# The attention mask written into the score banks by ScalarE, and four smaller moves

**Profile.** How to read it: one execution, slowest core, us unless ns; L and a number is a source line. 1 busy time by engine, 2 the same in 40 slices (tenths; PEclk the granted TensorE clock), 3 DMA queues, 4 the chain that set the end, 5 groups by cost and what they waited for, 6 DMA issues and landing times.

```text
span 572.8 us, 16243 instructions
## 1 busy us (share of the span) xinstructions
PE 519.8 (91%) x5561; PEld 423.7 (74%) x5561; DVE 391.1 (68%) x1204; ACT 335.8 (59%) x776; POOL 226.8 (40%) x419
## 2 busy tenths in 40 slices
PE   7799999899999999999989879888988888889997
PEld 4567877777777677677768557767877787778996
DVE  6567688778788778778866655646655555553875
ACT  4667887677687577677756422415666566653111
POOL 5001013235334424424531526613555555453651
PEclk9999999999999899999988877989999999999999
DMA  6260110320321222231111123776554444435994
GB/s 204 77 186 5 41 39 7 104 87 33 97 86 39 91 86 57 73 107 59 34 69 58 46 103 133 225 243 205 153 151 139 136 146 145 138 100 166 400 397 159
DMA packets 42558, 69.11 MB, mean 121 GB/s; under 512 B 9708, under 2 KB 28655, under 8 KB 42480
## 3 DMA queue, kind: packets, MB, share of 16 engines
q1 hardware_dynamic: 33984, 43.43, 24.3%
q0 software_dynamic: 6480, 17.31, 8.5%
q10 hardware_dynamic: 2016, 7.34, 3.8%
HBM read 36.40 MB, written 32.06 MB: 120 GB/s over the span
## 4 chain that ended last, share of the span: by engine, by line
PE 79%; ACT 7%; issue 5%; DVE 5%; another core or an unknown queue 1%; DMA 1%; POOL 0%; SPq 0%; ACTq 0%; DVEq 0%; POOLq 0%
PE ps L559 39%; PE ps L618 8%; PE ps L648 6%; PE ps L812 5%; PE ps L657 3%; PE ps L613 3%; PE ps L634 3%; PE ps L893 2%; PE ps L570 2%; ACT probs L992 2%; PE ps L663 2%; PE ps L702 2%; PE ps L910 1%; ACT vm L965 1%
## 5 line engine op out<-in xcount | busy, mean ns | idle before, releaser
L559 PE MATMUL ps<-wF,wA 128*128 x639 | 104.6, 302 | 10.3 <-issue 4.9
L503 POOL DMA_INDIRECT z_slots<-z,slot x64 | 64.5, 1008 | 123.5 <-PE ps L618 103.1
L544 POOL DMA_INDIRECT y_rows<-vm,dest x71 | 69.6, 980 | 76.6 <-DVE dest L1542 30.7
L559 PEld LDWEIGHTS ps<-wF,wA 128*128 128x128 f32 x639 | 84.5, 189 | 19.5 <-issue 17.9
L1198 DVE TRANSPOSE_TENSOR_REDUCE rmax<-ps 128x32 f32<-128x1024 f32 x64 | 79.7, 1245 | 18.1 <-PE ps L618 16.8
L992 ACT ACTIVATE probs<-ps 128x1024 f32<-128x1024 f32 x64 | 65.6, 1026 | 36.5 <-PE ps L634 35.7
L618 PE MATMUL ps<-bd,kT 64*128 64x256 f32 x512 | 69.9, 394 | 0.0
L559 PE MATMUL ps<-yT,wA 128*128 128x256 f32 x384 | 61.9, 299 | 1.5 <-DVE yT L1171 1.5
L618 PEld LDWEIGHTS ps<-bd,kT 64*128 64x128 f32 x512 | 51.8, 198 | 5.7
L559 PEld LDWEIGHTS ps<-yT,wA 128*128 128x128 f32 x384 | 50.0, 192 | 4.7 <-issue 2.1
L1525 DVE TENSOR_TENSOR wA<-ps,wA 128x256 fp32r<-128x256 f32 x71 | 30.1, 424 | 29.7 <-ACT wA L1123 26.0
(11 more groups left out here) (197 smaller groups left out, 1150.9 us busy)
## 6 DMA issues: line engine op xcount, KB each, us to landing
z<-z_slots SPq DMA_DIRECT2D x71, 136.0 KB
zT_scratch<-zT SPq DMA_DIRECT2D x16, 512.0 KB
bd<-y_rows SPq DMA_DIRECT2D x8, 512.0 KB, 10.5
out<-xs SPq DMA_DIRECT2D x16, 256.0 KB, 7.6
wraw_of<-wffn SPq DMA_DIRECT2D x10, 384.0 KB
xs<-x SPq DMA_DIRECT2D x7, 512.0 KB, 4.4
wA<-zT_scratch ACTq DMA_DIRECT2D x7, 512.0 KB, 5.3
z<-y_rows SPq DMA_DIRECT2D x4, 512.0 KB, 10.7
```

The lines of the kernel that those rows point to most:

```text
L503: eng.indirect_dma_start(z_slots, bass.IndirectOffsetOnAxis(ap=slot[:, c, j, t:t + 1], axis=0), z[:, c, t, :], None, bounds_check=E * REGI ...
L544: eng.indirect_dma_start(y_rows, bass.IndirectOffsetOnAxis(ap=dest[:, m:m + 1], axis=0), yo[:, m, :], None, bounds_check=K * T - 1, oob_is ...
L559: mm = eng.matmul(out, lhsT(a), rhs(b), start=start and n == 0, stop=stop and n == 2, skip_group_check=skip)
```

**Timings so far.**

| | before |
|---|---|
| median of 3 runs | 574.1 us (568.82 to 576.62) |
| the profiled execution: its time, its span | 574.86 us, 572.8 us |
| PE, DVE, ACT, POOL busy over the span | 91%, 68%, 59%, 40% |
| the same from 100 to 160 us (attention) | 56.99, 47.52, 43.19, 23.22 of 60 us |
| granted TensorE clock from 100 to 160 us | 0.97 |
| chain that ended last, share of PE, of ACT, of DVE | 79%, 7%, 5% |

**Reference program.**

```python
x = x + _L0_attn_ref(_layernorm(x, axis=-1), L0_attn_Wq, L0_attn_Wk, L0_attn_Wv, L0_attn_Wo)
x = x + _L0_ffn_ref(_layernorm(x, axis=-1), L0_ffn_gate_w, L0_ffn_lb_bias, ...)
# in the attention
allowed = (j <= i) & (j > i - window_size)
scores = jnp.einsum('bhqd,bhkd->bhqk', q, k) * scale + bias   # bias: 0 where allowed, else -inf
attn = jax.nn.softmax(scores, axis=-1)
out = jnp.einsum('bhqk,bhkd->bhqd', attn, v)
```

**Change tried.** ScalarE copies a mask from SBUF into the two score banks of block b + 2 after the exponential of block b; the score products accumulate onto it, and the mask matmuls are gone. The spreading of q over heads (three quarters of it zeros) is done by eight DMAs a group from SyncE, into a buffer zeroed once, instead of four ScalarE instructions; the heads now lie outermost in `bd`, so the products read it in pieces of 64. GpSimd instead of ScalarE normalises y, by subtracting the mean and multiplying. TensorE transposes the output of a block (`pvT_of`) between the two halves of a projection's last part, or after the transposes of y, instead of ahead of them. The store of zT moves from n = 1 to n = 2 in SyncE's order.

```diff
@@ SyncE
+                def q_by_heads(G, par):
+                    if G == 1:
+                        eng.wait_ge(s_bz, 1)
+                    eng.wait_ge(s_qs, G + 1)
+                    for c in range(2):
+                        for h in range(QH):
+                            p = slice(64 * c + HD * h, 64 * c + HD * (h + 1))
+                            eng.dma_start(bd[p, par, h, :, :, :].rearrange("p m n q -> p (m n q)"), qs[p, :]).then_inc(s_bd, 16)
...
                         if ahead or n < BPG - 1:
                             load_mrow(BPG * g + n + 1, (n + 1) % 2)
+                        if n == 1 and ahead:
+                            q_by_heads(g + 1, 1 - par)
...
-                        if n == 1 and old >= 2:
+                        if n == 2 and old >= 2:
                             store_zt(g - 2)
@@ GpSimd
+                def normalise_y(G):
+                    eng.wait_ge(s_rs[0], G + 1)
+                    eng.wait_ge(s_yTp, G)
+                    for t in range(TPG):
+                        eng.tensor_scalar(y[:, t, :], xs[:, TPG * G + t, :], mv[:, 0, t, 0:1], rstd[:, 0, t:t + 1],
+                                          ALU.subtract, ALU.mult).then_inc(s_yz[0], 1)
...
                 def step(g, turn, place, par, old, ahead):
-                    if g and g + 2 < NG:
-                        rstd_of(0, g + 3)
+                    if g + 2 < NG:
+                        if g:
+                            rstd_of(0, g + 3)
+                        normalise_y(g + 2)
@@ TensorE
-                def scores_of(b, par, n, mask):
+                def scores_of(b, par, n):
                     rows = [slice(64 * c, 64 * c + 64) for c in range(2)]
-                    for c in range(2):
-                        eng.matmul(S[n % 2][:, c, :].rearrange("p (h q) -> p h q", q=WIN), mask[rows[c], :],
-                                   identb[rows[c], 64 * c:64 * c + 64].unsqueeze(1).to_broadcast([64, HPT, WIN]),
-                                   start=True, stop=False)
+                    eng.wait_ge(s_seed, b + 1)
                     for m in range(KT):
                         for c in range(2):
-                            mm = eng.matmul(S[n % 2][:, c, m * QH * WIN:(m + 1) * QH * WIN],
+                            mm = eng.matmul(S[n % 2][:, c, m * QH * WIN:(m + 1) * QH * WIN].rearrange("p (h q) -> p h q", q=WIN),
                                             kT[rows[c], par, m, n:n + 2, :].rearrange("p a c -> p (a c)"),
-                                            bd[rows[c], par, m, n, :, :].rearrange("p h q -> p (h q)"),
-                                            start=False, stop=m == KT - 1)
+                                            bd[rows[c], par, :, m, n, :],
+                                            start=False, stop=m == KT - 1, skip_group_check=True)
...
-                        if (old or n) and (ahead or n < 3):
-                            pvT_of(b - 1)
                         if n == 3 and ahead == 2:
                             eng.wait_ge(s_v, g + 2)
                             yT_of(g + 2)
+                        if project:
+                            project(g + 1, (1,), (0,))
+                        if (old or n) and (ahead or n < 3):
+                            pvT_of(b - 1)
+                        if project:
+                            project(g + 1, (1,), (1,))
                         if n == 0 and old >= 2:
                             zT_of(g - 2, (place - 2) % GPB)
-                        if project:
-                            project(g + 1, (1,))
@@ ScalarE
+                def seed(b, n, first):
+                    after(eng, s_P, b - 1)
+                    eng.copy(S[n % 2].rearrange("p a (h q) -> p (a h) q", q=WIN),
+                             masks[:, int(first), :].unsqueeze(1).to_broadcast([P, HPT * 2, WIN])).then_inc(s_seed, 1)
...
                         exp_of(b, n, old == 0)
                         if old or n:
                             pv_copy(b - 1)
+                        if ahead or n < 2:
+                            seed(b + 2, n, n == 2 and place == GPB - 1)
...
-                        if n == 0 and ahead == 2:
-                            normalise_y(g + 2)
...
                         if n == 1 and ahead:
-                            q_by_heads(g + 1, 1 - par, (1, 2))
                             k_copy(g + 1, 1 - par)
...
-                        if n == 0 and ahead:
-                            q_by_heads(g + 1, 1 - par, (0,))
                         if n == 1 and ahead:
-                            q_by_heads(g + 1, 1 - par, (3,))
                             eng.wait_ge(s_k, g + 1)
```

More of the change, by code:

```diff
@@ L87, in layer @@
         wF = [sb(f"wF{a}", [P, E + NS, 6 * P], F32R) for a in range(2)]
-        bd = sb("bd", [P, 2, KT, BPG, QH, WIN])
+        bd = sb("bd", [P, 2, QH, KT, BPG, WIN])
         kT = sb("kT", [P, 2, KT, BPG + 1, WIN])
@@ L111, in layer @@
         rstd = sb("rstd", [P, 2, TPG])
-        mhalf, epsb, minus1 = (sb(name, [P, TPG]) for name in ("mhalf", "epsb", "minus1"))
-        minus_mean = sb("minus_mean", [P, 2, TPG])
+        mhalf, epsb = (sb(name, [P, TPG]) for name in ("mhalf", "epsb"))
         identf = sb("identf", [P, P])
-        identb = sb("identb", [P, P], BF16)
-        window_mask = sb("window_mask", [P, P], BF16)
-        mask_first = sb("mask_first", [P, P], BF16)
+        masks = sb("masks", [P, 2, WIN])
         onesf = sb("onesf", [P, P])
@@ L125, in layer @@
         cmp_gt, cmp_eq = sb("cmp_gt", [P, TPG, E, E]), sb("cmp_eq", [P, TPG, E, E])
-        maskf = cmp_gt[:, :, :, :].rearrange("p t e f -> p (t e f)")
         rank = sb("rank", [P, TPG, E])
@@ L155, in layer @@
         ya = [flat[:, c:c + K * TPG * D].rearrange("p (t j d) -> p j t d", j=K, t=TPG) for flat, n in (
-            (bd[:, :, :, :, :, :].rearrange("p a m n h q -> p (a m n h q)"), 4),
+            (bd[:, :, :, :, :, :].rearrange("p a h m n q -> p (a h m n q)"), 4),
             (z[:, :, :, :].rearrange("p g t c -> p (g t c)"), 2), (wraw, 2))
@@ L194, in layer @@
         s_w2 = sem("weights_vo_loaded")
+        s_warm, s_seed = sem("score_banks_written"), sem("scores_seeded_with_mask")
+        s_bd0, s_bz = sem("first_q_by_heads"), sem("other_heads_zeroed")
         s_masks, s_bd2 = sem("masks_ready"), sem("first_q_by_other_heads")
@@ L207, in layer @@
         s_ve = [sem(f"var_eps_{i}_ready") for i in range(2)]
-        s_mm, s_sh = sem("minus_mean_step"), sem("y_shift_ready")
         s_rs = [sem(f"rstd_{i}_ready") for i in range(2)]
@@ L432, in _ @@
                 chain(eng.memset(epsb[:, :], EPS))
-                chain(eng.memset(minus1[:, :], -1.0))
                 def rstd_of(which, value):
@@ L438, in rstd_of @@
                         after(eng, s_yz[0], TPG * (value - 1))
-                        eng.tensor_tensor(minus_mean[:, 0, :], mv[:, 0, :, 0], minus1[:, :], ALU.mult).then_inc(s_mm, 1)
                     eng.tensor_tensor(rstd[:, which, :], mv[:, which, :, 1], epsb[:, :], ALU.add).then_inc(s_ve[which], 1)
@@ L448, in _ @@
                 chain(eng.memset(neglo[:, :, :], 0.0))
                 eng.memset(shift[:, :, :], 0.0).then_inc(s_pad, 1)
-                eng.memset(rmax[:, :, :], 0.0).then_inc(s_pad, 1)
[L451 to L457, removed]
@@ L459, in _ @@
-                chain(eng.tensor_copy(window_mask[:, :], maskf[:, :]))
-                chain(eng.memset(maskf[:, 0:64], MASKED))
-                chain(eng.tensor_copy(mask_first[:, :], maskf[:, :]))
+                chain(eng.memset(masks[:, :, :], 0.0))
+                chain(eng.memset(masks[0:64, 1, :], MASKED))
+                for lo, which, q, base in ((0, 0, -1, -1), (64, 0, 1, 0), (64, 1, 1, 0)):
+                    sl = masks[lo:lo + 64, which, :]
+                    chain(eng.affine_select(out=sl, in_=sl, compare_op=ALU.is_ge, fill=MASKED, base=base,
+                                            pattern=[[q, WIN]], channel_multiplier=-q))
@@ L462, in _ @@
+                eng.memset(onesb[:, :], 1.0).then_inc(s_masks, 1)
+                eng.memset(rmax[:, :, :], 0.0).then_inc(s_pad, 1)
                 rstd_of(0, 1)
-                eng.wait_ge(s_id, 16)
-                eng.tensor_copy(identb[:, :], identf[:, :]).then_inc(s_masks, 1)
-                eng.memset(onesb[:, :], 1.0).then_inc(s_masks, 1)
                 chain(eng.memset(onesf[:, :], 1.0))
                 rstd_of(0, 2)
+                eng.memset(bd[:, 1, :, :, :, :].rearrange("p h m n q -> p (h m n q)"), 0.0).then_inc(s_bz, 1)
@@ L584, in q_of @@
                                          lambda b: yT[:, b, k, :], k == 0, k == KT - 1)
-                    if KT - 1 in chunks:
+                    if KT - 1 in chunks and KT - 1 in ks:
                         mm.then_inc(s_qp, 1)
@@ L605, in v_of @@
                                          lambda b: wA[:, b, 2, k, :], k == 0, k == KT - 1)
-                    if TPG - 1 in tiles:
```

(49 more changed lines are left out.)

**Forecast.** The prediction took TensorE to set the pace in the 64 attention blocks, with the loop through the maxima taking over in plain blocks. Its terms, 574 - 18 + 6 = 562, were rounded to 563 us, between 549 and 578.

**Effect.** Run time went up by 9.0%.

The changed kernel takes 623.3 us in the median of 10 runs (617.35 to 627.87), the kernel before 571.1 us beside it (567.17 to 576.62): a ratio of 1.0902, with a 95% interval of 1.0853 to 1.0951. The profiled execution took 625.83 us, with a span of 624.0 us at a granted TensorE clock of 0.948.

The account below looks back on a forecast made before the run.

Parts of the forecast that it names:

- a delay of the next loop load: SyncE's queue in the attention: eight more loads delay the next loop load by up to 0.5 us, 6 us counted over 16 groups.
- the way to end slower: Attention loop: the eight loads delay the loop's loads by 2 us a group, 32 us against 18 gained, about 588 us.
- the gap of 4.1 us: SyncE's queue between two loop loads: about 4.1 us free, where eight loads at 0.51 us each need 4.1 us.
- The gain of 18 us: 64 attention blocks: 0.1 x 32 and 0.32 x 32 from mask matmuls, 0.3 x 16 from later output transposes.
- 0.32 us for each pair of mask products: TensorE's chain in the attention: removing one pair a block gives at most 64 x 0.32 = 20.5 us.
- the loop through the maxima: Scores to shift through VectorE, TensorE and two small loads: 4.65 us, leaving perhaps 0.1 of 0.32 us in two plain blocks.
- sums of ScalarE's time: ScalarE in the attention: mask writes of 1.03 us a block balance the spreads and normalisations that leave, 4.1 against 4.1 us.

**Why the prediction of 563 us was wrong.**

**The main cause.** A group of 256 tokens takes four steps of TensorE, n = 0 to 3, and step n = 3 opens with the first scores of the next group. The spread of q by eight loads a group made the kernel slower. Put alone on the kernel before, it cost 7.3% (interval 6.3 to 8.3%), about 42 us, of the 9.0% that the whole change cost. The prediction had counted 6 us for it (a delay of the next loop load by up to 0.5 us a group) and named 2 us a group, 588 us, as the way to end slower. It took 0.51 us for an issue, 4.1 us for eight, and found as much free on SyncE's queue. Each issue takes 0.62 us, 4.99 us for eight, and 4.98 us when each moves an eighth of the bytes. And in eight of the groups the gap of 4.1 us was not free: a load of expert weights already stood in it (issued at 184.27, in the gap from 184.23 to 188.33 of the timeline before), which now follows the eight loads (0.58 us). Together that is 5.57 us. So the load of the negated maxima, which TensorE must have before it can shift the scores, was issued 1.67 us after its data were there in a group that the timeline shows, and the second of its two parts took 2.90 us to the shift instead of 1.68.

The weights load matters as much as the delay. In the eight groups where its 384 KB now go out just ahead of the two small loads of the maxima, the second of these took 2.70 to 2.94 us to the shift; in four of the other five from group 2 to 14 it took 1.74 to 1.77 us. With the eight loads alone on the kernel before, step n = 3, which needs the late maxima, took 6.96 to 9.28 us in the groups with a weights load and 5.47 and 5.48 us in groups 12 and 13 without one, where the load of the maxima was issued 0.95 us late; the kernel before has 5.75 us in the mean. This is read from the traces: no run moved the weights load by itself.

**A term that was missing.** The prediction had no term for the landing of q. The spread q must itself land before the first scores of the next group. Those scores waited 1.56 us for it in the group of the timeline, and from 100 to 320 us TensorE's products idled 14.0 us for it in ten waits; before, ScalarE wrote the buffer in time. Step n = 2 of a group, which ends with this wait, grew from 4.92 to 6.28 us, and step n = 3, where the late maxima are needed, from 5.75 to 7.41. With the loads alone on the kernel before, n = 2 grew by 1.60 us and n = 3 by 1.53: the missing term weighs as much as what stands in n = 3. With the same eight loads issued four and four, n = 2 fell to 5.22 us and the kernel took 603.6 us, 4.6% above the one before instead of 9.0%. Their number and bytes were the same, so their place in SyncE's order mattered; an eighth of the bytes at the old place brought nothing back (632.6 us).

The Trainium skill, page "DMA: Bandwidth & Descriptors", section "Issuing engines are not separate DMA queues", says that the time to initiate a DMA is usually small relative to the DMA itself. For one of these loads this trace agrees: its issue takes 0.62 us, and TensorE could start 2.0 us after the last one's issue began. For the eight in a row it does not: their issuing took 4.99 us, the scores could start 1.4 us after it, and an eighth of the bytes left 4.98 us of issuing.

**The gain of 18 us did not come.** The prediction counted 0.32 us for each pair of mask products wherever the loop through the maxima does not bind, at most 20.5 us for 64 blocks. That is the pair's share of the chain of waits, and taking the pair out gave less. The opening of step n = 2 in one group of each timeline, the kernel before first:

```profile
184.61 0.39 PE L613 MATMUL ps<-identb,window_mask 64*128 64x512 bf16 x2
184.84 1.03 PE L618 MATMUL ps<-bd,kT 64*128 64x256 f32 x8
185.91 1.25 DVE L1198 TRANSPOSE_TENSOR_REDUCE rmax<-ps 128x32 f32<-128x1024 f32 x1 [0.41 <-PE ps L618]
...
188.72 1.14 PE L622 MATMUL ps<-bd,kT 64*128 64x256 f32 x8
189.91 1.25 DVE L1202 TRANSPOSE_TENSOR_REDUCE rmax<-ps 128x32 f32<-128x1024 f32 x1
```

From the start of the pair to the end of the score products it took 1.25 us (in the median of groups 2 to 13), and from their own start 1.13 us without the pair. The three kernels with the pair and the five without it agree on this outside the stretches at the lower clock. So a block could gain 0.12 us and not 0.32, and 64 blocks some 8 us: this term was too large by more than half before anything stood against it.

With the loads taken away and the rest of the change kept, the kernel was still 3.5% slower than before (interval 2.2 to 4.7%). The larger part of this is the scatter of routed rows by GpSimd. In nine groups of that kernel's trace TensorE's signals in n = 3 reached ScalarE and VectorE about 2 us late, 0.6 us after the end of the second of two scatters, and in eight of the nine the granted clock then fell to 1.2 GHz, into n = 0. With the scatters paced one block earlier, n = 3 and n = 0 fell by 2.2 and 1.35 us between the two traces, n = 2 rose by 1.2, and the kernel came to 1.6% above the one before (interval 1.1 to 2.0%).

The kernel before has this hold too, mostly in a shorter form: the transposed maxima reached VectorE 2.2 us after the routing products began (some 1.0 us with the scatters moved out of this step), and in three groups 2.8 us; without the mask products it was 2.9 us in nine. The start of the routing products against the start of the first scatter sorts the groups within each kernel. In the groups where they began 0.07 us ahead of it, n = 3 took 5.4 us in the kernel before and 5.7 us without the mask products (groups 10 and 11); where they began at about the same time (0.03 us behind to 0.02 us ahead) it took 6.3 to 6.7 us before, and where they began 0.13 to 0.18 us behind, without the mask products, 7.2 to 7.8 us. That the removed mask products moved TensorE from just ahead of the scatter to just behind fits this, but no run tested it by itself.

**The rest.** With the scatters paced alike in both, the change without its loads took 20.69 us a group and the kernel before 20.77. In groups 2 and 3, where there are no scatters yet, it is 19.4 against 18.8 us: n = 2 and n = 0 won 0.1 us each, as the 0.12 us above allow, n = 1 and n = 3 lost 0.4 each. The traces suggest why. In n = 3 the mask write of 1.03 us stands in ScalarE's order ahead of the copy of the router's logits, which starts 1.1 us later against TensorE's logits products (1.76 us after their start instead of 0.69, group 3). This can be a part only: in group 1, which copies no logits yet, n = 3 lost 0.25 us. In n = 0 the transposes of z now follow the projection, so ScalarE's copies of zT, q and the attention output come later, and TensorE's next product with v waits for the last of them; in group 1, which has no transposes of z yet, n = 1 won 0.2 us. The timeline of the change without its loads, with the scatters earlier:

```profile
180.91 0.58 ACT L957 CAST zT<-ps 128x512 fp32r<-128x512 f32 x1 [0.95 <-PE ps L574]
...
181.40 0.59 ACT L974 COPY qs<-ps 128x512 f32<-128x512 f32 x1
...
182.02 0.27 ACT L1019 CAST oT<-ps 128x128 fp32r<-128x128 f32 x1
...
182.32 0.29 DVE L1234 TENSOR_TENSOR oT<-ps,oT 128x128 fp32r<-128x128 f32 x1
...
182.76 0.65 PE L649 MATMUL ps<-probs,vm 128*32 128x64 f32 x32
```

The prediction had compared sums of ScalarE's time, and these held: 1.03 us for a mask write, and the work that left ScalarE balanced it. What it did not do is put the mask write and the moved transposes into the order of ScalarE's other copies. None of these small parts was run alone. Two slips of the prediction change nothing: its terms add up to 562 us and not 563, and the scores of the first of the 64 blocks come at 14 us and not at 40.

**What stays open.** Why a scatter holds TensorE's signals is not shown. The release 0.6 us after a scatter's end fits the long holds; in the shorter ones of the kernel before, it came some 0.15 us ahead of the second scatter's end. The profile only models the ends of TensorE's products, so whether the products or their signals are late is open too. The two main costs also do not add: the loads alone cost 7.3% and the change without them 3.5%, but both together 9.0%. In the whole change TensorE, late from the wait for the load of the maxima, begins the routing products 1.3 to 2.3 us after the first scatter in groups 4 to 11 and has the maxima 1.3 to 1.7 us later instead of 2.9, so the wait for the loads covers part of the hold.

**What to carry to other kernels.**

Count what each issue costs on the queue that issues it, and then lay the issues into the order in which that queue's other loads become ready: eight small loads between two loads of a tight loop delay the second one by what their issue time exceeds the queue's free time, and may push a large load right in front of it. Ask also who waits for the eight loads themselves. Price an instruction that is to go by what its neighbours take without it: the pair of 0.32 us in the chain was worth 0.12. Moving work off an engine whose sum has room can gain nothing if what replaces it stands ahead of a copy that the critical engine waits for; here this was read from traces and not run. Where an engine is released at a time that fits no recorded releaser, look at what else ends a constant time earlier, move that, and see whether the wait moves along.

**What the hardware showed that was not expected.**

- SyncE takes 0.62 us to issue a load of 16 rows within SBUF, with 2 KB a row or with 256 bytes (4.99 and 4.98 us for eight).
- TensorE's signals came 0.51 to 0.64 us after the end of an indirect scatter of GpSimd in the long holds, in whichever step the scatter was placed (n = 3, n = 2, n = 1 in three kernels). The Trainium skill, page "SBUF — State Buffer", section "SBUF: two separate sides", says that TensorE's ports wait for no other engine, so a shared port would not explain it. No run here shows what does.
- The mask pair shows as 0.32 us in the chain of waits, and the score products end only 0.12 us sooner after their start without it (1.13 us) than after the pair's start with it (1.25 us).
- GpSimd normalises 128 x 256 elements in 1.24 us, ScalarE in 0.60 us. VectorE's own normalisation of z, which now overlaps GpSimd's, rose from 388 to 470 ns.
